# A routed-expert tower on one core: emptied slots, doubled rows, read-back and unread products moved or dropped

### What is the reference?

```python
h = tok(x, ...)                        # embedding + position, layer norm, 3-tap conv, GLU, layer norm
h = h + attn(_layernorm(h), Wq, Wk, Wv)    # q, k, v thresholded to 0/1; (score > 0.1), causal, times v
h = h + ffn(_layernorm(h), ...)
# ffn:
topk_w, topk_idx = jax.lax.top_k(softmax(xf @ Wr + br), 2)
topk_w = topk_w / jnp.maximum(topk_w.sum(-1, keepdims=True), 1e-09)
for e in range(16):
    o = gelu(xf @ W1[e] + b1[e]) @ W2[e] + b2[e]
    y = y + combine[:, e:e + 1] * o
return xf + y
```

### What was edited?

ACT instead of POOL writes the zeros of `empty_rows`, in a new step behind its prologue. ACT normalizes each row of `stage` once instead of twice, and a new step copies the group's four sequences to the second half of `stage` in one instruction. POOL scatters the first copies of a group before its second copies, in the same places of its order. The read-back goes in DMAs of two sequences each, the first products on SyncE's queue and the second ones on ACT's. The `fill` products of the last group and behind it are gone; those of the first group stay.

```diff
-            sc01=(54.1, 70.0, 84.6, 96.6),
-            sc10=(59.9, 74.7, 86.0, 98.0),
...
+            sc01=(62.5, 77.3, 89.9, 100.6),
+            sc10=(54.1, 70.0, 84.6, 96.6),
...
+            twin=(48.6, 61.8, 76.6, 91.6),
+            empty=(11.0, 11.0, 11.0, 11.0),
...
-        FILL = dict(centred=8, onehot=13, x1T=5, z_normed=8, thr=3, spk=7, routed=3, h1T=6, chosen=7, bins=2, rows=3, perm=7)
+        FILL = dict(centred=8, onehot=13, x1T=5, z_normed=0, thr=0, spk=0, routed=0, h1T=0, chosen=0, bins=0, rows=0, perm=0)
...
+        def read_back(engine, g, k, got):
+            await_results(engine, g)
+            for s in range(g * GS, (g + 1) * GS, 2):
+                row = k * T + s * P
+                engine.dma_start(gathered[k][:, s:s + 2, :],
+                                 results[row:row + 2 * P, :].rearrange("(s p) d -> p s d", p=P)).then_inc(got[s // 2], 16)
...
-            for s in range(SEQS):
-                sp.wait_ge(finished, s + 1)
-                sp.dma_start(out[s], final[:, s, :]).then_inc(stored, 16)
+            def store(g):
+                for s in range(g * GS, (g + 1) * GS):
+                    sp.wait_ge(finished, s + 1)
+                    sp.dma_start(out[s], final[:, s, :]).then_inc(stored, 16)
+
+            read_back(sp, 0, 0, got_first)
+            store(0)
+            read_back(sp, 1, 0, got_first)
+            read_back(sp, 2, 0, got_first)
+            store(1)
+            read_back(sp, 3, 0, got_first)
+            store(2)
+            store(3)
...
-            link(pool.memset(empty_rows, 0.0))
             pool.iota(empty_rows[:, :, D], pattern=[[1, PAGES]], base=TOPK * T, channel_multiplier=PAGES,
                       allow_small_or_imprecise_dtypes=True).then_inc(empty_ready, 1)
...
-                pool.wait_ge(h1_normed, TOPK * (g * GS + s + 1))
+                if k == 0:
+                    pool.wait_ge(h1_normed, g * GS + s + 1)
+                else:
+                    pool.wait_ge(twin_ready, g + 1)
...
+            def empty(g):
+                if g != 0:
+                    return
+                act.wait_ge(ident_ready, 2)
+                act.activation(empty_rows[:, :, 0:D], x1T[:, 0, 0, 0:1].unsqueeze(2).broadcast_to([P, PAGES, D]),
+                               ACT.Copy).then_inc(empty_ready, 1)
...
                 for s in range(GS):
-                    for k in range(TOPK):
-                        act.activation(stage[:, k, g * GS + s, 0:D], blocks(bank[5], s), ACT.Identity,
-                                       scale=rstd[:, 2, g, s:s + 1],
-                                       bias=shift[:, 2, g, s:s + 1]).then_inc(h1_normed, 1)
+                    act.activation(stage[:, 0, g * GS + s, 0:D], blocks(bank[5], s), ACT.Identity,
+                                   scale=rstd[:, 2, g, s:s + 1],
+                                   bias=shift[:, 2, g, s:s + 1]).then_inc(h1_normed, 1)
+
+            def twin_rows(g):
+                seqs = slice(g * GS, (g + 1) * GS)
+                act.wait_ge(h1_normed, GS * (g + 1))
+                act.activation(stage[:, 1, seqs, 0:D], stage[:, 0, seqs, 0:D], ACT.Copy).then_inc(twin_ready, 1)
...
-            for s in range(SEQS):
-                if s % GS == 0 and (s == 0 or tiles_before(s // GS) > tiles_before(s // GS - 1)):
-                    await_results(act, s // GS)
-                for k in range(TOPK):
-                    row = k * T + s * P
-                    act.dma_start(gathered[k][:, s, :], results[row:row + P, :]).then_inc(got[s], 16)
+            for g in range(GROUPS):
+                read_back(act, g, 1, got_second)
...
-                dve.wait_ge(got[s], 16 * TOPK)
+                dve.wait_ge(got_first[s // 2], 16)
...
+                dve.wait_ge(got_second[s // 2], 16)
...
-                    pe.wait_ge(h1_normed, TOPK * GS * g)
+                    pe.wait_ge(h1_normed, GS * g)
```

More of the change, by code:

```diff
@@ L214, in tower_kernel @@
             "logits_psum", "chosen_ready", "rank_psum", "slots_ready", "old_rows_out"))
+        twin_ready = sem("twin_ready")
         last_rows_out, full_ready, fulls_psum, perm_ready, list_psum, list_ready = map(sem, (
@@ L224, in tower_kernel @@
             "t_w", "t_dest", "t_xT_psum", "t_xT", "t_h_psum", "t_act", "t_y_psum", "t_y"))
-        got = [sem(f"got{s}") for s in range(SEQS)]
+        got_first = [sem(f"got_first{s}") for s in range(SEQS // 2)]
+        got_second = [sem(f"got_second{s}") for s in range(SEQS // 2)]
         finished, stored = sem("finished"), sem("stored")
@@ L276, in tower_kernel @@
             sc00=(52.9, 68.8, 83.4, 95.4),
-            sc01=(54.1, 70.0, 84.6, 96.6),
-            sc10=(59.9, 74.7, 86.0, 98.0),
[L279 to L282, removed]
+            sc01=(62.5, 77.3, 89.9, 100.6),
+            sc10=(54.1, 70.0, 84.6, 96.6),
+            sc11=(63.7, 78.5, 91.1, 101.8),
+            sc20=(59.9, 74.7, 86.0, 98.0),
+            sc21=(66.3, 80.9, 92.4, 103.2),
+            sc30=(61.1, 75.9, 89.7, 99.2),
             sc31=(67.5, 82.1, 93.6, 104.4),
@@ L336, in _ @@
                 sp.dma_start(wqkv[:, i, :], w).then_inc(qkv_in, 16)
-            sp.wait_ge(empty_ready, 1)
+            sp.wait_ge(empty_ready, 2)
             sp.dma_start(slots.rearrange("(p r) d -> p r d", p=P), empty_rows).then_inc(cleared, 16)
@@ L530, in evacuate_list @@
                 act.activation(page_list[:], bank[3][0:1, 0:OLD_TILES], ACT.Copy).then_inc(list_ready, 1)
-            front(prologue=prologue, wturn=weights_out, list2=evacuate_list, tanh=gate_tanh, a=gate_a, n2=norm_z, h0T=evacuate_h0T,
+            front(prologue=prologue, wturn=weights_out, list2=evacuate_list, empty=empty, twin=twin_rows, tanh=gate_tanh, a=gate_a, n2=norm_z, h0T=evacuate_h0T,
                   tb2=evacuate_thr, rows=norm_h1)
@@ L563, in make_base @@
                     act.wait_ge(sd_ready, 1)
-                    act.wait_ge(h1_normed, TOPK * SEQS)
+                    act.wait_ge(h1_normed, SEQS)
                 act.activation(base[:, s, :], stage[:, 0, s, 0:D], ACT.Identity, scale=base_scale[:, 1, s:s + 1],
```

### Where does the old version spend its time?

One profiled execution on the slowest core, in us unless ns is written; L12 is line 12 of the kernel. 1 busy time (PEld: TensorE's weight loads), 2 busy tenths in 40 slices (PEclk: granted clock), 3 DMA queues, 4 the chain that ended last, 5 costly groups with the idle time before them and its releaser, 6 DMA issues.

```text
span 186.6 us, 3296 instructions
## 1 busy us (share of the span) xinstructions
PE 138.7 (74%) x838; PEld 95.9 (51%) x838; DVE 114.0 (61%) x433; ACT 77.4 (41%) x239; POOL 100.9 (54%) x131
## 2 busy tenths in 40 slices
PE   5179899989978799757988569989999999700000
PEld 2054334435535555437434239889999999600000
DVE  3926353264947967945678853877667776344734
ACT  1143012251283094082106236889988778400000
POOL 8900000202222678776847777777787877777600
PEclk9955999999999999995899957999999999975555
DMA  2377899700000101101100146345555611256743
GB/s 62 88 340 340 254 331 289 264 0 5 0 0 0 31 17 44 43 28 48 43 28 28 57 99 128 94 124 123 137 135 139 155 52 54 79 167 187 218 137 101
DMA packets 21136, 20.85 MB, mean 112 GB/s; under 512 B 3351, under 2 KB 18573, under 8 KB 20861
## 3 DMA queue, kind: packets, MB, share of 16 engines
q1 hardware_dynamic: 13648, 13.31, 25.1%
q0 software_dynamic: 2528, 5.20, 8.0%
q10 hardware_dynamic: 4940, 2.13, 4.4%
HBM read 11.21 MB, written 9.41 MB: 111 GB/s over the span
## 4 chain that ended last, share of the span: by engine, by line
PE 26%; POOL 15%; issue 8%; ACT 8%; DMA 6%; DVE 5%; ACTq 2%; POOLq 1%; SPq 1%; DVEq 0%
PE bank L1153 10%; PE bank L1143 9%; POOL slots L441 8%; ACT stage L522 5%; POOL results L454 4%; PE bank L1134 2%; DMA xt<-slots 2%; DMA results<-y_sb,dest 2%; ACTq L575 2%; DMA slots<-stage,slot_of 1%; ACT buf_a L504 1%; PE bank L977 1%; POOL rstd L422 1%; POOL rstd L432 1%; DMA buf_b<-results 1%
## 5 line engine op out<-in xcount | busy, mean ns | idle before, releaser
L454 POOL DMA_INDIRECT results<-y_sb,dest x47 | 46.4, 988 | 14.3 <-issue 9.4
L441 POOL DMA_INDIRECT slots<-stage,slot_of x32 | 31.9, 998 | 12.2 <-issue 9.6
L554 ACT ACTIVATE act_hT<-bank,tile_b 128x128 f32<-128x128 f32 x94 | 31.2, 404 | 8.2 <-PE bank L1143 7.8
L1153 PE MATMUL bank<-tile_w,act_hT 128*128 128x128 f32 x188 | 30.0, 283 | 0.2 <-ACT act_hT L554 0.2
L1143 PE MATMUL bank<-xtT,tile_w 128*128 128x128 f32 x188 | 29.8, 283 | 0.1
L1143 PEld LDWEIGHTS bank<-xtT,tile_w 128*128 128x128 f32 x188 | 25.7, 199 | 0.4 <-ACT xtT L544 0.4
L1153 PEld LDWEIGHTS bank<-tile_w,act_hT 128*128 128x128 f32 x188 | 25.1, 194 | 0.7 <-ACT act_hT L554 0.4
L896 PE MATMUL bank<-ident_b 128*128 128x512 bf16 x72 | 21.8, 451 | 1.9 <-POOL ident_b L388 1.9
L966 PE MATMUL bank<-x1T,convw_sb 128*128 128x512 f32 x48 | 22.2, 599 | 0.5 <-DVE x1T L649 0.5
L873 DVE TENSOR_TENSOR y_sb<-bank,fb_bc 128x128 f32<-128x128 f32 x47 | 13.7, 291 | 14.2 <-PE bank L1153 14.1
L862 DVE COPY tile_w<-w_sb 128x512 f32 x47 | 19.9, 425 | 3.9 <-issue 2.5
(11 more groups left out here) (205 smaller groups left out, 224.0 us busy)
## 6 DMA issues: line engine op xcount, KB each, us to landing
slots<-w_sb SPq DMA_DIRECT2D x1, 3096.0 KB, 8.8
xt<-slots SPq DMA_DIRECT2D x47, 64.5 KB, 2.4
w_sb<-in_L_ffn_W_dram SPq DMA_DIRECT2D x1, 2048.0 KB, 8.2
fb_bc<-in_L_ffn_b_dram SPq DMA_DIRECT2D x1, 1024.0 KB, 5.3
buf_a<-results ACTq DMA_DIRECT2D x16, 64.0 KB, 2.2
buf_b<-results ACTq DMA_DIRECT2D x16, 64.0 KB, 2.4
out_dram<-buf_c SPq DMA_DIRECT2D x16, 64.0 KB, 2.1
results<-y_sb,dest POOLq DMA_INDIRECT x47, 2.6
```

What stands on the lines that cost most here:

```text
L441: pool.indirect_dma_start(out=slots, out_offset=bass.IndirectOffsetOnAxis(ap=slot_of[:, g, k, s:s + 1].bitcast(U32), axis=0), in_=stage[:, ...
L454: pool.indirect_dma_start(out=results, out_offset=bass.IndirectOffsetOnAxis(ap=dest[:, j:j + 1].bitcast(U32), axis=0), in_=y_sb[:, j % YB, ...
L554: last = act.activation(act_hT[:, b, c, :], bank[(2, 3, 5)[b]][:, c * P:(c + 1) * P], ACT.Gelu, bias=tile_b1[:, c, j:j + 1])
L1153: last = pe.matmul(bank[(4, 7)[j % 2]][:, 0:D], act_hT[:, b, c, :], tile_w[:, j % WB, HID + c * D:HID + (c + 1) * D], start=(c == 0), stop ...
```

### How long did it take before?

| what | value |
|---|---|
| median of three runs | 189.77 us (187.29 to 189.87) |
| the profiled execution | 188.33 us, of which the span is 186.6 us |
| PE busy | 138.7 us (74%) |
| DVE busy | 114.0 us (61%) |
| POOL busy | 100.9 us (54%) |
| ACT busy | 77.4 us (41%) |
| granted PE clock, 80 to 90 us | 0.68 |
| granted PE clock, 90 to 98 us | 0.97 |
| granted PE clock, 106 to 112 us | 0.62 |
| granted PE clock, 124 to 160 us | 1.00 |
| result scatters (L454) | 47, mean 988 ns busy |

### What did the forecast say?

Behind 97 us POOL's unbroken scatter train was taken to set the time, so gains must come before or after it: 4.7 + 2.8 + 1.3 - 2 + 1.2 = 8 us off about 189, giving 181 us, range 177.5 to 184.5.

### Did it help?

The edit saved 5.0% of the run time.

The kernel takes 177.32 us (median of four, 176.79 to 178.93) beside 188.53 us for the kernel before. The ratio is 0.950, 95% interval 0.939 to 0.960: faster. In a later series of six, beside eleven runs of the kernel before, it took 177.28 us against 187.41 us, ratio 0.941, interval 0.935 to 0.947. A ratio compares means over the executions within 1.5% of the fastest of their kernel; a median counts every execution.

What follows compares the result with a forecast made beforehand.

Steps and rivals of the forecast that it cites:

- The hold would be gone and the front move up by 4.7 us: At the start: without POOL's memset the DVE subtraction takes about 0.3 us instead of 5.03, moving the front up 4.7 us.
- Four of eight normalizations would leave the chain twice: Ahead of 97 us: eight normalizations stand twice on the chain; four leave each time, 1.4 us apiece, 2.8 in all.
- Dropping the unread products would bring 1.3 us and cost 2 us of clock: Ahead of 97 us: dropped fills free about 1.3 us; granted clock near half from 90 to 98 us costs about 2.
- The second group of three products: The next such piece of dropped fills on the chain: with it, the first three's 0.65 us become about 1.3 us.
- The last reads would end 1.2 us sooner: Behind the scatter train: two queues of two larger reads replace ACT's eight reads and end about 1.2 us sooner.
- GpSimd's train of scatters would stay as it is: From 97.07 to 175.26 us: POOL's 13 row and 47 result scatters, about 1.27 us apiece, stay untouched.
- The half clock would hold on through the tiles: Strongest way to end slower: without fills PE needs about 2 us per tile, time near 215 us; slower given 0.02.

Runs made afterwards that it cites:

- the repeat of the kernel after: The kernel after run again with nothing changed: 177.28 us median of six, ratio 0.941 to the kernel before; its profiled execution, 179.16 us, is the slowest of the six.

### Why was the prediction right in direction and small in size?

The forecast was 181 us, with a range of 177.5 to 184.5; the kernel took 177.32 us, 0.2 us below the range, and 177.28 us in a second series. Faster by over 2% was given 0.93, and it came: the ratio was 0.950 (0.939 to 0.960), then 0.941 (0.935 to 0.947).

The main cause is the start. GpSimd's memset of the slot buffer (4.09 to 9.35 us) held a small DVE subtraction for 5.03 us, and PE waited behind it. With only the zeros put back on GpSimd, the kernel took 183.95 us against 177.28 for the whole change in the same series: 6.7 us, of the 10.1 by which the whole change shortened the kernel before there (187.41 us). With only the zeros moved to ACT, the kernel took 180.47 us beside 188.99 for the kernel before: 8.5 us. With the memset left in place and the subtraction written as tensor_tensor instead of tensor_scalar, it took 0.29 us in the midst of the memset, and the kernel 183.76 us (0.976): the instruction's form decides whether it is held.

The Trainium skill ("SBUF — State Buffer", section "Who interferes with whom") says that DVE and GpSimd share a pair of SBUF ports as a lock, that tensor_scalar can take it, and that tensor_tensor does not collide with a GpSimd instruction that only writes. By that rule the traces agree: 5.03 us of one form under the memset, 0.29 us of the other.

Point by point:

- The hold would be gone and the front move up by 4.7 us. The mechanism was right, the size was the term that was off most. PE had its table 4.3 us earlier, not 4.7, but the first product with the one-hot tokens came 6.1 us earlier in the profiled execution (19.37 to 13.23), and the direct comparison gives 6.7 us. The forecast took every product behind the table at its old duration. Before, PE stood idle 4.20 us ahead of the table, and sixteen small products took 1.87 us and the 13 unread ones 5.15; in the kernel after they took 1.05 and 4.61 us, and with the zeros alone moved 1.07 and 2.97 us. That the idle time made the difference is not shown: of the six traces without it, two have the 16 products at 1.87 us again. So a part of the 6.1 us is luck of the execution; the mean over these six traces is 5.3 us earlier than over the two with the hold.
- Four of eight normalizations would leave the chain twice, 2.8 us in all. Right, with 3.4 us in the trace of the kernel that had them back, of which up to 0.8 is PE's rate; the times of that kernel (179.12 us) do not show it clear of the noise. The first 1.4 us stood exactly; the second also took away a wait of GpSimd ahead of the last scaling, 2.37 us before, 1.75 with eight normalizations back, none in the kernel after and 0.30 in its repeat.
- Dropping the unread products would bring 1.3 us and cost 2 us of clock, 0.7 us lost on balance. The loss did not come against the kernel before, and that term was mis-sized by about 1 us. The half clock did not come from 80 to 86 us, where it was 0.97, but from 74 to 80 us (0.50), at the projections, and again from 86 us on (0.59 from 86 to 92), behind the products that the last scaling waits for. At the projections, four small products of 0.66 us in all took 1.09, eight products of 1.06 us took 1.91. With the unread products put back into the kernel after, that part runs at full clock and the last scaling comes 0.9 us sooner. But in the kernel before the same two groups took 1.11 and 1.92 us with the unread products in place, behind a wait of 2.00 us for ACT. From the first product with the one-hot tokens to the last scaling it takes 77.33 us with eight normalizations and no unread products, and 76.80 to 77.70 us with both. So the 3.8 us by which this stretch shrank (77.70 to 73.93) are the normalizations' 3.4 and 0.4 that is within that spread, where the forecast had 2.1 (2.8 + 1.3 - 2). The second group of three products, which the forecast also counted, cost nothing: from the scores to the attention products it is 1.23 us with it (94.30 to 95.53 before) and without (84.23 to 85.46 after).
- The last reads would end 1.2 us sooner. From the last result scatter to the end it took 11.34, 11.28 and 10.34 us in the three traces with the old read-back, and 9.82, 9.82, 9.60, 9.61 and 9.75 in the five with the new one: means of 10.99 and 9.72, so 1.3 us. No run isolates it.
- GpSimd's train of scatters would stay as it is. Right: 78.2 us from the last scaling to the last result scatter before, 78.3 after.
- The half clock would hold on through the tiles (215 us). It did not come. The clock was 0.50 from 90 to 98 us and PE still at the slower rate in the first tiles, yet GpSimd found the first result ready when it came (a gap of 0.31 us, its usual one), and from there PE needed 1.0 us per tile, under GpSimd's 1.27.

### What carries over to other kernels?

Look for a short instruction with a duration far over its kin (5.03 us beside 0.29 for the same shape), and then for what runs on the engine it may share something with; another form of the instruction can be as good a cure as moving the neighbour's work. Time saved at the start reached the end here (with the zeros alone moved, the last scaling came 8.9 us earlier and the last scatter 9.1), and it can come out larger or smaller by the rate at which PE happens to run the products behind it (the first product with the one-hot tokens at 11.41 to 15.27 us in six traces with the table at 5.3). Products that nothing reads are judged by the rate of the real ones behind them, in the kernel as it will be: beside four normalizations they were worth 0.9 us although three stood in front of a real product, beside eight of them nothing that could be seen.

### What did the runs show of the hardware?

The record of the granted clock is not always the rate of the products at the start. In the repeat of the kernel after the stretch from 8 to 11 us reads (us; busy time and count of PE, its weight loads, DVE, ACT and GpSimd; granted clock, DMA share, GB/s)

```profile
8.00:11.00 3.00, 2.23 (x9) 1.07 (x8) 1.76 (x4) 1.58 (x3) 0.00 (x0) 1.00 0.00 0
```

a clock of 1.00. Yet two products that start at 8.12 us took 0.63 us, as in the kernel before at a clock of 0.50 (12.46 us), and 0.38 us in the first trace of the kernel after. The rate is read from the durations there.

The span of one program differed by 2.0 us between two executions, and 1.9 of these stand already at the first product with the one-hot tokens, behind products at the slower rate. The Trainium skill ("TensorE: Matmul & The Clock Gate", section "What's actually happening") says that the number of slow products at a kernel's start varies from run to run; the two traces of the kernel after agree, with sixteen small products at 1.05 and 1.87 us and the first product with the one-hot tokens at 13.23 and 15.12 us.

Not every DVE instruction is held by the memset. In the kernel before, two batch-norm aggregations that started at 4.13 and 4.23 us, with the memset running since 4.09, took 0.18 and 0.14 us, the same as without it; both tensor_scalar instructions behind them were held, the smaller one (16x128) for 4.89 us.
